# One ring of seven weight buffers for both feed-forward layers, in place of rings of three and four

**Trace summary.** One profiled execution on the slowest core, in us unless ns is written; L12 is line 12 of the kernel. 1 busy time (PEld: TensorE's weight loads), 2 busy tenths in 40 slices (PEclk: granted clock), 3 DMA queues, 4 the chain that ended last, 5 costly groups with the idle time before them and its releaser, 6 DMA issues.

```text
span 2778.3 us, 40951 instructions; the slowest of 8 cores (2761.8 to 2778.3 us)
## 1 busy us (share of the span) xinstructions
PE 2572.7 (93%) x12486; PEld 1163.1 (42%) x12486; DVE 1661.4 (60%) x2188; ACT 1206.5 (43%) x1716; POOL 74.4 (3%) x113
## 2 busy tenths in 40 slices
PE   3999999999999981999999999999999999999998
PEld 1444444444444440444344444444444444444443
DVE  3354545677777736557557657557557557557543
ACT  2455553444554422642542542542542542542541
POOL 0000000000000000000000000000000000000000
PEclk9999999999999995999999999999999999999999
DMA  9644442456655313223323423423423323323332
GB/s 177 176 150 151 140 143 83 119 162 175 164 150 138 103 37 96 81 99 110 126 88 112 135 85 108 133 81 122 134 79 122 131 80 124 124 85 126 111 100 89
DMA packets 108257, 329.95 MB, mean 119 GB/s; under 512 B 8466, under 2 KB 25106, under 8 KB 99858
## 3 DMA queue, kind: packets, MB, share of 16 engines
q1 hardware_dynamic: 80706, 235.06, 26.0%
q0 software_dynamic: 27344, 92.28, 12.1%
HBM read 272.78 MB, written 65.01 MB: 122 GB/s over the span
## 4 chain that ended last, share of the span: by engine, by line
PE 44%; DVE 8%; DMA 5%; issue 3%; ACT 1%; DVEq 0%; SPq 0%; ACTq 0%; POOL 0%; POOLq 0%
PE fa L759 15%; PE ga L788 11%; PE fc L759 8%; PE gc L788 4%; PE fb L759 4%; PE gb L788 3%; DMA w1r<-wq 2%; DVE ff L984 2%; DMA w2r<-wq 2%; DVE acc L1116 1%; DVE ff L986 1%; DVE ff L1003 1%; DVE acc L1094 1%; ACT fsq L851 1%; DMA xb<-xmid 1%
## 5 line engine op out<-in xcount | busy, mean ns | idle before, releaser
L759 PE MATMUL fa<-xop,w1r 128*128 128x512 f16 x2048 | 493.7, 381 | 26.5 <-DMA w1r<-wq 19.1
L788 PE MATMUL ga<-hop,w2r 128*128 128x512 bf16 x2048 | 474.7, 380 | 43.7 <-DMA w2r<-wq 28.0
L788 PEld LDWEIGHTS ga<-hop,w2r 128*128 128x128 fp8e4 x2048 | 199.0, 98 | 293.6 <-issue 62.9
L759 PEld LDWEIGHTS fa<-xop,w1r 128*128 128x128 fp8e4 x2048 | 194.3, 98 | 282.1 <-issue 65.3
L759 PE MATMUL fc<-xop,w1r 128*128 128x512 f16 x1024 | 264.2, 380 | 16.6 <-DVE xop L1028 15.3
L788 PE MATMUL gc<-hop,w2r 128*128 128x512 bf16 x1024 | 241.9, 379 | 11.6 <-DVE acc L1116 6.3
L308 PE MATMUL pb<-xns,wgs 128*128 128x512 bf16 x1024 | 239.3, 379 | 0.0
L275 PE MATMUL pb<-xns,wa 128*128 128x512 bf16 x1024 | 225.3, 381 | 1.9 <-DVE inv L558 1.0
L335 PE MATMUL pb<-qs,wos 128*128 128x512 bf16 x1024 | 226.4, 379 | 0.2 <-DVE qs L535 0.2
L286 PE MATMUL pb<-wvs,xns 128*128 128x512 bf16 x1024 | 223.6, 379 | 0.0
L927 ACT COPY t<-fa 128x512 f32<-128x512 f32 x128 | 72.9, 569 | 327.7 <-PE fa L759 327.7
(11 more groups left out here) (118 smaller groups left out, 3189.6 us busy)
## 6 DMA issues: line engine op xcount, KB each, us to landing
prep<-wu_t SPq DMA_DIRECT2D x64, 1024.0 KB, 5.4
w1r<-wq SPq DMA_DIRECT2D x128, 448.0 KB, 4.5
w2r<-wq SPq DMA_DIRECT2D x128, 448.0 KB, 4.5
xf<-x_t SPq DMA_DIRECT2D x64, 512.0 KB, 4.6
out_t<-acc POOLq DMA_DIRECT2D x32, 1024.0 KB, 5.7
xmid<-xmo SPq DMA_DIRECT2D x16, 1024.0 KB, 7.8
xb<-xmid POOLq DMA_DIRECT2D x8, 2048.0 KB, 17.3
xr<-xmid POOLq DMA_DIRECT2D x32, 512.0 KB, 7.8
```

What stands on the lines that cost most here:

```text
L759: mm = e.matmul(bank[:], w[:, OP[P], kc, :], xop[:, OP[P], kc, :], start=(P in (1, 2, 5) and kc == 0), stop=(kc == 3), skip_group_check=True)
L788: mm = e.matmul(bank[:], w2r[(2 * q + k // 4) % 4][:, OP[P], k % 4, :], hop[:, k, OP[P], :], start=(P in (1, 2, 5) and k == 0), stop=(k == ...
```

**Old kernel.**

| | us |
|---|---|
| time before, median of 3 runs (2777.17 to 2781.12) | 2780.08 |
| the profiled execution's own time | 2779.93 |
| its span, slowest of 8 cores (2761.8 to 2778.3) | 2778.3 |
| TensorE busy, share of the span | 2572.7 (93%) |
| VectorE busy, share of the span | 1661.4 (60%) |
| ScalarE busy, share of the span | 1206.5 (43%) |
| DMA, mean over the span | 119 GB/s |
| TensorE idle ahead of first-layer matmuls into fa, of it for w1r | 26.5, 19.1 |
| TensorE idle ahead of second-layer matmuls into ga, of it for w2r | 43.7, 28.0 |
| issue to landing of one weight unit, median | 4.5 |

**Reference program.**

```python
x = x + attn(layernorm(x))   # chunked linear attention, 32 sequences x 2048 x 1024, first phase
x = x + ffn(layernorm(x))    # second phase; the change is here

def ffn(x, W1, b1, W2, b2):  # W1 4096 x 1024, W2 1024 x 4096, weights rounded to -1, 0, 1
    h = gelu(x @ ternary(W1).T + b1)
    return h @ ternary(W2).T + b2
```

**Modification.** The two rings become one of seven buffers, with one semaphore for each buffer. Units are numbered in the order of their use, 16 to a half (8 of the first layer, then 8 of the second), and unit `u` goes into buffer `u % 7` when unit `u - 7`, of either layer, is done. Loads are issued by the same engine in the same order, with the same sizes. The second unit of an output group is waited for at its own first matmul (`k == 4`) and no longer together with the first one.

```diff
+        RING = 7
+        unit_1 = lambda g: 16 * (g // 8) + g % 8
+        unit_2 = lambda q, r: 16 * (q // 4) + 8 + 2 * (q % 4) + r
-        s_w1 = [sem(f"s_w1_{j}") for j in range(3)]
-        s_w2 = [sem(f"s_w2_{j}") for j in range(4)]
+        s_wu = [sem(f"s_wu{j}") for j in range(RING)]
...
-            w1r = [sb2(f"w1r{j}", [128, 7, 4, 128], FP8) for j in range(3)]
-            w2r = [sb2(f"w2r{j}", [128, 7, 4, 128], FP8) for j in range(4)]
+            wur = [sb2(f"wur{j}", [128, 7, 4, 128], FP8) for j in range(RING)]
...
             def sync2(e):
-                def load_w1(g):
-                    if g >= 3:
-                        e.wait_ge(s_f[4], g - 2)
-                    e.dma_start(flat(w1r[g % 3]), unit_out(g % NQ)).then_inc(s_w1[g % 3], 16)
-
-                def load_w2(q):
-
-                    p, m = (q // 4) % 2, q % 4
-                    for r in (0, 1):
-                        k = 2 * q + r
-                        if k >= 4:
-                            e.wait_ge(s_q[4], q - 1)
-                        e.dma_start(flat(w2r[k % 4]), unit_out(16 + 4 * m + 2 * p + r)).then_inc(s_w2[k % 4], 16)
-
-                for b in range(nblk):
-                    for p in (0, 1):
-                        for n in range(8):
-                            load_w1(b * NQ + p * 8 + n)
-                        for m in range(4):
-                            load_w2(b * 8 + p * 4 + m)
+                def free(u):
+
+                    v, r = divmod(u, 16)
+                    if r < 8:
+                        e.wait_ge(s_f[4], 8 * v + r + 1)
+                    else:
+                        e.wait_ge(s_q[4], 4 * v + (r - 8) // 2 + 1)
+
+                for u in range(2 * nblk * 16):
+                    v, r = divmod(u, 16)
+                    p = v % 2
+                    if u >= RING:
+                        free(u - RING)
+                    src = p * 8 + r if r < 8 else 16 + 4 * ((r - 8) // 2) + 2 * p + (r - 8) % 2
+                    e.dma_start(flat(wur[u % RING]), unit_out(src)).then_inc(s_wu[u % RING], 16)
...
                 def f1(P, g):
                     b, n = divmod(g, NQ)
-                    w = w1r[g % 3]
+                    u = unit_1(g)
+                    w = wur[u % RING]
                     if P == 1:
-                        e.wait_ge(s_w1[g % 3], 16 * (g // 3 + 1))
+                        e.wait_ge(s_wu[u % RING], 16 * (u // RING + 1))
...
                 def f2(P, q, k0=0, k1=8):
...
                         if P == 1:
-                            e.wait_ge(s_w2[(2 * q) % 4], 16 * (q // 2 + 1))
-                            e.wait_ge(s_w2[(2 * q + 1) % 4], 16 * (q // 2 + 1))
+                            u = unit_2(q, 0)
+                            e.wait_ge(s_wu[u % RING], 16 * (u // RING + 1))
...
                     for k in range(k0, k1):
+                        if P == 1 and k == 4:
+                            u = unit_2(q, 1)
+                            e.wait_ge(s_wu[u % RING], 16 * (u // RING + 1))
...
-                        mm = e.matmul(bank[:], w2r[(2 * q + k // 4) % 4][:, OP[P], k % 4, :], hop[:, k, OP[P], :],
+                        mm = e.matmul(bank[:], wur[unit_2(q, k // 4) % RING][:, OP[P], k % 4, :], hop[:, k, OP[P], :],
```

**Predicted.** The prediction took TensorE to set the feed-forward pace, often standing still for late weight units. From 2780 us it took off 47 for those waits, added 5 for VectorE waits and 6 at the start: 2744 us, range 2733 to 2762.

**Outcome.** The kernel now needs 1.0% less time.

| | before | after |
|---|---|---|
| executions compared, us | 2777.2 to 2785.0 | 2751.0 to 2754.9 |
| ratio, 95% interval | | 0.9898 [0.9878, 0.9918] |
| span of the profiled execution, slowest core | 2778.3 (core 3) | 2749.9 (core 0) |
| mean of the eight cores' spans | 2768.4 | 2746.1 |
| TensorE waits that end on a weight unit, slowest core | 47.1 | 0 |

The change makes the kernel about 1% faster, 28 us.

What follows compares the result with a forecast made beforehand.

Steps and rivals of the forecast that it cites:

- Nearly all 47 us go: Feed-forward phase: TensorE's waits for late first- and second-layer weight units, 47.1 us in all, nearly all vanish with seven-unit notice.
- At the start four more units beside the load of the layer norm's input cost 6 us: Start of feed-forward: seven units, not three, leave beside xb's load, which the layer norm awaits; up to 8.7 us, taken as 6.
- 5 us turn into waits for VectorE: Starts of output groups, where the matmul also needs a VectorE sum: 5 us of the removed unit waits become waits for sums.
- The feared slower way, VectorE filling all 47 us: VectorE really gates output groups and block edges, its waits fill all 47 us, start costs 9 us: 2789 us; slower given 0.04.

**Why the prediction was right, and where it was off.**

The main cause of the gain is the order of use: with one ring, each unit of weights is ordered seven units ahead of its use, so TensorE's waits for late units, 47.1 us on the slowest core (41.0 to 47.1 over the eight), fall to nothing. The ring alone, with both units of a group still waited for together, gives the whole ratio (0.9901 against 0.9898). The later wait for a group's second unit, put alone into the old kernel, gives about half of it (2767.4 us against 2780). A shared ring of only five buffers, with the later wait kept, also leaves at most 1.2 us of such waits on any core. So the old kernel did not lack buffers; it had tied them to layers, and while one layer ran, the other's lay full or empty and could not be used for what came next.

Step by step:

- "Nearly all 47 us go": right. All went.
- "At the start four more units beside the load of the layer norm's input cost 6 us": right. The first feed-forward matmul came 5.8 us later. With those four units held back until that input had landed, the kernel took 2742.7 us, and TensorE's wait for the first layer norm was 29.8 us in the mean of the eight cores, where it had been 35.8 with seven units at once and 29.6 in the old kernel. (The upper bound of 8.7 us given for this term comes out as 8.5 from its own figures, 1.8 MB at the rate of 3.4 MB in 16 us.)
- "5 us turn into waits for VectorE": the term that was mis-sized. The place was right: the output groups in the first half of each block, where VectorE also adds up the next block's layer norm. But 10.5 us came back as waits.
- The clock was not in the sum at all. VectorE now makes TensorE wait 2.1 us once in each of seven blocks. Behind five of these seven waits on the slowest core the granted clock is half for a few microseconds, and 16 matmuls take 5.31 us in place of 3.61: 8.5 us in all. When VectorE's layer-norm sums were cut short in the changed kernel and these waits vanished, TensorE's busy time fell from 2573.3 to 2561.0 us. The cost hides in the comparison of before and after, since the old kernel lost time at half clock behind four of its late units, so the busy times are alike (2572.7 and 2573.3 us). It is therefore not why the sum missed, but a gain that the change could have had: with VectorE relieved in both kernels, the change is worth some 50 us, not 28.
- The sum of 2744 us was 7 to 11 us too low against 2751 to 2755 us, well inside the range of 2733 to 2762. By the traces, the gain is 28.4 us where the sum had 36. Of the 7.6 us between them, 5.5 us are VectorE's waits; the other terms came out within 0.6 us each, and 1.8 us were not traced.
- The feared slower way, VectorE filling all 47 us, did not come: VectorE took back 10.5 us, and only in the first halves, where it has the layer norm's sums. In the second halves a wait of 1.5 to 2.2 us for a unit went with nothing in its place.

One part of the gain lies in the metric. The mean of the eight cores' spans fell by 22.3 us, the slowest by 28.4: before, the cores lay 16.5 us apart, and the slowest was also the one with the most late units; after, they lie 6.9 us apart.

With the later wait alone put into the old kernel, the waits for second-layer units fell from 29.2 to 9.3 us in the mean of the eight cores, more than the 15 us that the four matmuls going ahead in each group were taken to be worth at most. Why they fell further was not settled.

**What to carry to other kernels.**

Where tiles of one size are loaded in a known order for two consumers, give them one ring in that order: the notice of each load is then the length of the ring, whoever uses it, and fewer buffers may do. Look at what else moves when a longer ring fills for the first time; here a load on the path to the first matmul lost 5.8 us to it, and holding the extra loads back gave it back. And when a wait is taken off the critical engine, look at the engine that had used that time: what it gives back can be more than the wait, because the clock may fall behind it, as it did here behind five of seven such waits.

**What was not expected of the hardware.**

- The length of a wait does not decide in these runs whether the clock falls behind it. In the changed kernel the same wait of 2.11 us comes once in each of seven blocks. On the slowest core half clock follows five of them (the next 8 matmuls take 2.79 to 3.39 us) and not the other two (1.89 us); on each of the eight cores it follows four or five of the seven. In the kernel before, on its slowest core, half clock follows waits for a unit of 2.68, 2.74, 3.73 and 3.77 us, and not those of 2.72, 3.04 and 3.12 us. What decides it stays open. Two of the seven waits, then two of the kernel before:

```profile
1200.93 1.89 PE L789 MATMUL gc<-hop,wur 128*128 128x512 bf16 x8 [2.11 <-DVE acc L1117]
1404.40 2.79 PE L789 MATMUL gc<-hop,wur 128*128 128x512 bf16 x8 [2.11 <-DVE acc L1117]
```

```profile
1541.53 1.89 PE L759 MATMUL fa<-xop,w1r 128*128 128x512 f16 x8 [3.12 <-DMA w1r<-wq]
1751.45 3.48 PE L759 MATMUL fa<-xop,w1r 128*128 128x512 f16 x8 [3.73 <-DMA w1r<-wq]
```

- Busy time is no measure of work done: cutting only VectorE's work lowered TensorE's busy time from 2573.3 to 2561.0 us with the same 12486 matmuls.
